# Weight products of cross-attention moved into the end of self-attention, first keys and values of self-attention handed over earlier

**Profile.** How to read it: one execution, slowest core, us unless ns; L and a number is a source line. 1 busy time by engine, 2 the same in 40 slices (tenths; PEclk the granted TensorE clock), 3 DMA queues, 4 the chain that set the end, 5 groups by cost and what they waited for, 6 DMA issues and landing times.

```text
span 2401.2 us, 36107 instructions
## 1 busy us (share of the span) xinstructions
PE 2173.5 (91%) x13420; PEld 1162.4 (48%) x13420; DVE 1944.3 (81%) x2251; ACT 1358.1 (57%) x2972; POOL 1434.0 (60%) x714
## 2 busy tenths in 40 slices
PE   8999989999988888888888888888887899999999
PEld 5666654575533333333333333333332466666457
DVE  5666657647699999999999999999999466665674
ACT  4554443434566766767667676666764454554433
POOL 2343322212489988889898898889887143333130
PEclk9999999999999999999999999999998899999999
DMA  3000001000100000000000000000000000000000
GB/s 130 1 1 1 1 5 52 1 1 1 73 31 1 1 4 5 14 1 1 3 5 14 1 1 4 5 3 1 1 10 5 1 1 1 1 1 1 0 1 18
DMA packets 9403, 24.17 MB, mean 10 GB/s; under 512 B 1361, under 2 KB 5809, under 8 KB 8209
## 3 DMA queue, kind: packets, MB, share of 16 engines
q1 hardware_dynamic: 9232, 21.87, 2.6%
HBM read 20.82 MB, written 1.05 MB: 9 GB/s over the span
## 4 chain that ended last, share of the span: by engine, by line
PE 48%; DVE 30%; issue 18%; ACT 2%; POOL 1%; DMA 0%; DVEq 0%; POOLq 0%
DVE ps L1255 14%; DVE arena L1260 8%; PE ps L347 6%; PE ps L364 6%; PE ps L388 5%; PE ps L375 5%; PE ps L632 4%; PE ps L1012 3%; PE ps L944 2%; PE ps L395 2%; PE ps L352 2%; PE ps L607 2%; DVE arena L701 2%; PE ps L595 2%; DVE arena L703 2%
## 5 line engine op out<-in xcount | busy, mean ns | idle before, releaser
L1368 POOL TENSOR_TENSOR arena<-arena 128x1280 f32<-128x1280 f32 x256 | 757.5, 2964 | 119.5 <-DVE arena L1260 119.5
L1260 DVE TENSOR_TENSOR_SCAN arena<-arena,ps 128x640 f32<-128x640 f32 x512 | 761.3, 1487 | 17.7
L1012 PE MATMUL ps<-arena,rep 32*128 32x320 f32 x2048 | 420.9, 487 | 152.2 <-DVE arena L1260 139.3
L1183 ACT ACTIVATE arena<-ps 128x638 f32<-128x638 f32 x512 | 358.5, 700 | 299.1 <-PE ps L1004 286.9
L556 POOL TENSOR_TENSOR arena<-arena 128x1024 f32<-128x1024 f32 x128 | 242.3, 1893 | 426.9 <-DVE arena L491 426.9
L1004 PE MATMUL ps<-arena,rate 32*128 32x320 f32 x2048 | 420.8, 487 | 0.0
L1255 DVE TENSOR_TENSOR ps<-ps,arena 128x640 f32<-128x640 f32 x512 | 415.0, 811 | 4.9 <-PE ps L1012 4.6
L450 ACT ACTIVATE arena<-ps,arena 128x256 f32<-128x256 f32 x512 | 235.5, 472 | 270.7 <-DVE arena L485 270.7
L267 DVE COPY arena<-ps 128x512 f32<-128x512 f32 x432 | 285.8, 685 | 116.8 <-PE ps L388 73.2
L1012 PEld LDWEIGHTS ps<-arena,rep 32*128 32x128 f32 x2048 | 156.6, 185 | 418.9 <-DVE arena L1260 336.0
L264 ACT ACTIVATE arena<-ps 128x512 f32<-128x512 f32 (+2 forms) x384 | 203.1, 530 | 224.2 <-PE ps L612 72.9
(11 more groups left out here) (167 smaller groups left out, 3374.8 us busy)
## 6 DMA issues: line engine op xcount, KB each, us to landing
bq<-in_bq SPq DMA_DIRECT2D x5, 1024.0 KB, 7.2
bo<-in_bo SPq DMA_DIRECT2D x3, 1024.0 KB, 13.4
m<-in_mtaps SPq DMA_DIRECT2D x4, 512.0 KB, 6.4
resid<-in_x SPq DMA_DIRECT2D x4, 256.0 KB, 4.2
wk<-in_wk SPq DMA_DIRECT2D x2, 512.0 KB, 4.2
wv<-in_wv SPq DMA_DIRECT2D x2, 512.0 KB, 7.2
wo<-in_wo SPq DMA_DIRECT2D x2, 512.0 KB, 8.1
wf<-in_wf SPq DMA_DIRECT2D x2, 512.0 KB, 9.2
```

Source lines behind the costliest of these rows:

```text
L1012: mm = nc.tensor.matmul(ps_u(n, k), rep[rows, q * 8:q * 8 + 8, :].rearrange("p e n -> p (e n)"), B["u"][rows, p, i, :], start=True, stop=True)
L1183: nc.scalar.activation(B["da"][:, n % DEEP, :, 1:SEQ], ps_dt_pair[:, :, 1:SEQ], ACT.Exp).then_inc(s["da"], 1)
L1260: nc.vector.tensor_tensor_scan(whole(B["h"], n % HDEEP), whole(B["da"], n % DEEP), ps_dbu(n), 0.0, ALU.mult, ALU.add).then_inc(s["h"], 1)
L1368: nc.gpsimd.tensor_tensor(both, both, B["csb"][:, p:p + 1, :].to_broadcast([P, 4, SEQ]), ALU.mult).then_inc(s["hc"], 2)
```

**Starting point.**

| what | before |
|---|---|
| median of 3 runs | 2402.15 us (2397.84 to 2402.24) |
| profiled execution | 2402.89 us, span 2401.2 us |
| TensorE busy | 2173.5 us (91%) |
| VectorE, ScalarE, GpSimd busy | 81%, 57%, 60% |
| first self-attention, first keys start | 19.15 us |
| last residual of it starts | 343.09 us |
| first scores of the cross-attention behind it start | 373.28 us |
| last self-attention, first keys start | 1894.34 us |
| its last residual starts | 2220.77 us |
| first scores of the cross-attention behind it start | 2250.97 us |
| scores of one step (L364), at 29.19 and at 40.10 us | 1.13 us |
| first keys of the first self-attention (L347) | 3.69 us |
| granted TensorE clock, mean | 0.985 |

**Reference program.**

```python
def attention(x, ctx, wq, wk, wv, wo, bo):   # 16 heads of 64
    q, k, v = x @ wq, ctx @ wk, ctx @ wv     # split in heads
    sim = einsum('bhid,bhjd->bhij', q, k) * scale
    out = einsum('bhij,bhjd->bhid', softmax(sim), v)
    return merge_heads(out) @ wo + bo

h = layer_norm(x, g1, b1); x = x + attention(h, h, ...)        # self
x = x + attention(layer_norm(x, g2, b2), context, ...)         # cross
x = x + geglu_ff(layer_norm(x, g3, b3))
```

**Modification.** Four weight-product units (`fold_unit`) are issued in the last two self steps and behind them, the other four between the fourth and the fifth key of cross-attention; their copies move with them. The norms of cross-attention and of the third norm wait per chunk for the residual instead of for the last one. At the start of self-attention VectorE's program interleaves norm chunks, weight copies and key copies, TensorE's first keys wait for the first chunk, and VectorE copies two of the first four value tiles in place of ScalarE. PSUM banks are renamed to suit, and `kx` of self-attention lies behind `p` in the arena. Block 1 keeps its order.

```diff
-        for n, fold_bank, kx_bank in (("cross0", 4, 4), ("cross1", 0, 0), ("cross3", 4, 4)):
-            ph[n].update(fold_bank=fold_bank, kx_bank=kx_bank, beside_front=n == "cross1")
+        for n in ("cross0", "cross1", "cross3"):
+            ph[n].update(groups=1 if n == "cross1" else PAIRS, beside_front=n == "cross1")
...
-            ph[n] = dict(k=4 * k, ready=(ln["done"], 4 * k + 4), bank=0 if n in ("ln02", "ln32") else 4, **ln)
+            ph[n] = dict(k=4 * k, ready=(ln["done"], 4 * k + 4), banks=(4, 5, 7, 6) if n in ("ln03", "ln33") else (4, 5, 6, 7), **ln)
...
+        def fold_unit(s, u):
+
+            per = HEADS * P // s["groups"]
+            a, b = (wk2, bq2) if u < 4 else (wv2, bo2)
+            a = a[:].rearrange("p g c -> p (g c)")
+            b = b[:].rearrange("p g c -> p (g c)")
+            n = min(per, BANK)
+            for at in range((u % 4) * BANK, (u % 4 + 1) * BANK, n):
+                g = at // per
+                mm = nc.tensor.matmul(ps[0:CTX_DIM, u % 4, at % BANK:at % BANK + n], a[:, g * CTX_DIM:(g + 1) * CTX_DIM], b[:, at:at + n], start=True, stop=True)
+            mm.then_inc(s["foldm_full"], 1)
+
+        def fold_tensor(pe, s, weights):
             pe.wait_ge(*weights)
-            per = HEADS * P // groups
             for u in range(UNITS):
-                a, b = (wk2, bq2) if u < 4 else (wv2, bo2)
-                a = a[:].rearrange("p g c -> p (g c)")
-                b = b[:].rearrange("p g c -> p (g c)")
                 if u >= 4:
                     pe.wait_ge(s["foldm_d"] if u % 2 else s["foldm_a"], s["folds"] + (u - 4) // 2 + 1)
-                n = min(per, BANK)
-                for at in range((u % 4) * BANK, (u % 4 + 1) * BANK, n):
-                    g = at // per
-                    mm = nc.tensor.matmul(ps[0:CTX_DIM, s["fold_bank"] + u % 4, at % BANK:at % BANK + n], a[:, g * CTX_DIM:(g + 1) * CTX_DIM], b[:, at:at + n], start=True, stop=True)
-                mm.then_inc(s["foldm_full"], 1)
+                fold_unit(s, u)
...
+        def ln_keys_vector(dve, lnp, g, b, s, scale):
+            fold_copy(dve, dve_copy, s, 1, scale)
+            fold_copy(dve, dve_copy, s, 3, scale)
+            ln_center(dve, lnp)
+            ln_scale(dve, lnp, 0, g, b)
+            ln_scale(dve, lnp, 1, g, b)
+            key_copy(dve, dve_copy, s, 1, s["kx_d"])
+            ln_scale(dve, lnp, 2, g, b)
+            key_copy(dve, dve_copy, s, 3, s["kx_d"])
+            ln_scale(dve, lnp, 3, g, b)
+            fold_copy(dve, dve_copy, s, 5, scale)
+            fold_copy(dve, dve_copy, s, 7, scale)
+            for h in range(5, HEADS, 2):
+                key_copy(dve, dve_copy, s, h, s["kx_d"])
+
+        def ln_keys_scalar(act, lnp, s, scale):
+            fold_copy(act, act_copy, s, 0, scale)
+            fold_copy(act, act_copy, s, 2, scale)
+            ln_scalar(act, lnp)
+            key_copy(act, act_copy, s, 0, s["kx_a"])
+            key_copy(act, act_copy, s, 2, s["kx_a"])
+            fold_copy(act, act_copy, s, 4, scale)
+            fold_copy(act, act_copy, s, 6, scale)
+            for h in range(4, HEADS, 2):
+                key_copy(act, act_copy, s, h, s["kx_a"])
+
+        def key_copy(eng, copy, s, h, signal):
+            eng.wait_ge(s["kx_full"], 2 * s["seqs"] + h + 1)
+            copy(cross_buffers(s)["kx"][:, h, :], ps[:, h % 4, :]).then_inc(signal, 1)
...
-            pe.wait_ge(s["fold_free"], (s["folds"] + WBANKS) // 2)
-            pe.wait_ge(s["fold_done"], (s["folds"] + WBANKS) // 2)
-            pe.wait_ge(*lnp["ready"])
...
+                if T == steps - 2:
+                    pe.wait_ge(s["exp"], T + 1)
+                    tail(0)
...
                 transposes(T)
+                if T == steps - 2:
+                    tail(1)
...
-            for k in range(4):
-                key(first, k, 4 + k)
+            pe.wait_ge(s["fold_free"], s["folds"] // 2 + 2)
+            pe.wait_ge(s["fold_done"], s["folds"] // 2 + 1)
+            pe.wait_ge(lnp["done"], lnp["k"] + 1)
+            for k, bank in enumerate((0, 1, 2, 4)):
+                key(first, k, bank)
             scores(first * STEPS)
+            pe.wait_ge(s["fold_done"], s["folds"] // 2 + 2)
+            pe.wait_ge(s["key_free"], first * STEPS + 3)
             for k in range(4, 6):
                 key(first, k, k - 2)
+            pe.wait_ge(*lnp["ready"])
+            pe.wait_ge(s["key_free"], first * STEPS + 4)
             for i in range(4):
-                if i != 1:
-                    pe.wait_ge(s["key_free"], first * STEPS + min(i + 1, 4))
                 value(first, i, 4 + i)
             pe.wait_ge(s["key_free"], first * STEPS + 6)
             scores(first * STEPS + 1)
             pe.wait_ge(s["value_free"], first * QUADS + 4)
             self_slots(s, slot)
+            tail(2)
             head_outputs(first + BATCH - 1, QUADS - 1)
+            tail(3)
...
             exps(first * STEPS + 1)
-            value(2)
-            value(3)
...
+            def first_value(i):
+                dve.wait_ge(s["value"], first * QUADS + i + 1)
+                dve_copy(v[:, first % 2, i // 2, (i % 2) * BANK:(i % 2 + 1) * BANK], ps[:, 4 + i, :]).then_inc(s["value_free"], 1)
...
+            ln_center(dve, lnp)
+            ln_scale(dve, lnp, 0, g, b)
+            if 1 in folds:
+                self_fold_copy(dve, dve_copy, s, 1, s["fold_done"])
+            ln_scale(dve, lnp, 1, g, b)
+            key(first, 0, 0)
+            key(first, 1, 1)
+            ln_scale(dve, lnp, 2, g, b)
+            self_fold_copy(dve, dve_copy, s, 3, s["fold_done"])
+            key(first, 2, 2)
+            ln_scale(dve, lnp, 3, g, b)
+            key(first, 3, 4)
             maxima(first * STEPS)
             for k in range(4, 6):
                 key(first, k, k - 2)
+            first_value(2)
+            first_value(3)
...
+            folded = (s["foldm_d"], s["foldm_a"])
+            copied = (s["kx_d"], s["kx_a"])
+            pe.wait_ge(s["foldm_a"], s["folds"] + UNITS // 4)
+            pe.wait_ge(s["foldm_d"], s["folds"] + UNITS // 4)
             for h in range(HEADS):
-                if h >= 4:
-                    pe.wait_ge(s["kx_a"] if h % 2 == 0 else s["kx_d"], s["seqs"] + (h - 4) // 2 + 1)
+                if h == 4 and not s["beside_front"]:
+                    for u in range(4, UNITS):
+                        pe.wait_ge(copied[(u + 1) % 2], s["seqs"] + (u - 4) // 2 + 1)
+                        fold_unit(s, u)
+                if 4 <= h < UNITS and not s["beside_front"]:
+                    pe.wait_ge(folded[(h + 1) % 2], s["folds"] + h // 2 + 1)
+                elif h >= 4:
+                    pe.wait_ge(copied[(h + 1) % 2], s["seqs"] + (h - 4) // 2 + 1)
                 at_key(h)
-                nc.tensor.matmul(ps[:, s["kx_bank"] + h % 4, :], m2[:, h, :], ctxT[:], start=True, stop=True).then_inc(s["kx_full"], 1)
-            pe.wait_ge(s["kx_a"], s["seqs"] + HEADS // 2)
-            pe.wait_ge(s["kx_d"], s["seqs"] + HEADS // 2)
...
                 for i in range(2):
+                    if b == 0 and t == 0:
+                        pe.wait_ge(s["kx_a"], s["seqs"] + 7 + i)
+                        pe.wait_ge(s["kx_d"], s["seqs"] + 4 + 4 * i)
...
+        def self_chunks(s):
+            return [(s["res"], (s["seqs"] + 2 * c + 2) * 2) for c in range(4)]
+
+        def cross_chunks(s):
+            return [(s["resid"], s["seqs"] + 2 * c + 3) for c in range(4)]
...
+            def tail0(u):
+                if u == 0:
+                    pe.wait_ge(ld["cross0"], 80)
+                fold_unit(cross0, u)
...
-            self_tensor(pe, self0, ph["ln01"], (ld["self0"], 32))
-            ln_tensor(pe, ph["ln02"], [self_done(self0)] * 4)
-            fold_tensor(pe, cross0, PAIRS, (ld["cross0"], 80))
+            self_tensor(pe, self0, ph["ln01"], (ld["self0"], 32), tail0)
+            ln_tensor(pe, ph["ln02"], self_chunks(self0))
             cross_tensor(pe, cross0, ph["ln02"]["ready"], xn_source)
-            ln_tensor(pe, ph["ln03"], [resid_done(cross0)] * 4)
-            fold_tensor(pe, cross1, 1, (ld["cross1"], 64))
+            ln_tensor(pe, ph["ln03"], cross_chunks(cross0))
```

More of the change, by code:

```diff
@@ L184, in ln_tensor @@
                 pe.wait_ge(*before[c])
-                nc.tensor.matmul(ps[:, s["bank"] + c, :], mean_w[:], tokens(2 * c, 2), start=True, stop=True).then_inc(s["mean"], 1)
+                nc.tensor.matmul(ps[:, s["banks"][c], :], mean_w[:], tokens(2 * c, 2), start=True, stop=True).then_inc(s["mean"], 1)
             for c in range(4):
                 pe.wait_ge(s["sq"], s["k"] + c + 1)
-                nc.tensor.matmul(ps[:, s["bank"] + c, :], mean_w[:], sq[:, c, :], start=True, stop=True).then_inc(s["var"], 1)
+                nc.tensor.matmul(ps[:, s["banks"][c], :], mean_w[:], sq[:, c, :], start=True, stop=True).then_inc(s["var"], 1)
         def ln_scalar(act, s):
@@ L196, in ln_scalar @@
                 act.wait_ge(s["var"], s["k"] + c + 1)
```

(94 more changed lines are left out.)

**Predicted.** Where the change acts, TensorE was taken to set the pace or wait for one copy. Joints 10, third norms 1, first start 6 and second start 9 sum to 26 us off 2402.15, giving 2376 us, range 2368 to 2390.

**Effect.** The edit saved 1.1% of the run time.

| | before | after |
|---|---|---|
| median (runs) | 2402.19 us (2397.84 to 2403.33, 4 runs) | 2374.3 us (2373.11 to 2375.26, 4 runs) |
| profiled execution's span | 2401.2 us | 2373.0 us |
| TensorE busy | 2173.5 us | 2168.3 us |

The ratio of the times is 0.9887, with a 95% interval of 0.987 to 0.9904: 27 us, or 1.1%, faster (the medians differ by 27.9 us). TensorE's busy time fell by 5.2 us only, so 23 of the 28 us of span are idle time that went. Most of the rest is, on balance, pieces that ran at full clock where they had run at half.

A forecast was written before the change was run, and what follows sets the result against it.

The forecast's parts named there:

- The joints: Joint of self- and cross-attention, twice: half the weight products hidden, two copy waits gone; about 5.0 us each, 10 in all.
- the price: End of self-attention: hidden weight products lengthen it by 0.6 us, of which the norm's start without a wait returns 0.5.
- The first start: Start of the first self-attention: VectorE copies two values ahead of the second exponentials; net about 6 us.
- The wait, put at about 1 us: Start of self-attention: TensorE's 4.26 us wait for ScalarE's value copies shrinks to about 1 us.
- The step that spoke of VectorE reaching its first maxima 1.2 us later: First self-attention: VectorE, waiting for keys among the norm's chunks, reaches the first maxima 1.2 us later, against the gain.
- The second start: Start of the second self-attention: keys, 6.53 us after 3.10 us of waiting, start 1.8 us earlier; about 9 us gained.
- The condition: Second start of self-attention: the gain of about 9 us holds if TensorE's clock stays up.
- The third norm: Third norm, twice: starts without waiting for the last residual; 0.5 us each, 1 us in all.
- That the loops keep the gain: Loops behind each start: they run in a fixed order bound by TensorE, so the gain should be kept.
- The way to a slower time: Starts and joints: VectorE stalls on keys inside the norm, TensorE's clock falls in new gaps; 2412 us, slower given 0.03.

**Why the prediction was right.**

Predicted were 2376 us (2368 to 2390) for the changed kernel; measured were 2374.3 us, from 2402.19 us. The main cause is TensorE's idle time, taken from its path at four places: at the two starts of self-attention (6.0 and 9.1 us in the trace) and at its two joints with cross-attention (5.85 us each, net). At the starts about half of the gain is the half clock that had followed the waits and is gone with them. With the two starts put back alone the kernel took 2391.9 us, and with the joints and the third norm put back alone 2388.7 us, both between the two.

- **The joints were put at 5.0 us each; 5.85 us were measured.** The forecast hid half of the weight products in idle times of self-attention's last steps and took two waits for copies off the path. The mechanism held: 32.21 us from the last projection to cross-attention's first maxima became 26.07 us in both joints. From the chains: 3.46 us of weight products off the path, 0.87 us of waiting ahead of the keys, 0.83 us behind them, 0.51 us for the residual ahead of the norm, and 0.50 us in the norm's and the keys' pieces (3.43 instead of 3.70, and 3.44 + 10.30 instead of 13.97). The last term wasn't in the sum: in the profile a batch of pieces that starts out of a wait is a little longer than one that follows on its predecessor. The other miss is the price: the hidden units were said to lengthen the self-attention by 0.6 us, and they lengthened it by 0.29 us. When the same four units of weight products were issued behind the last projection instead, each joint took 3.45 us more and the kernel 2379.8 us, so it is hiding that gains this part. The other terms of the joint are read from the two chains; no run puts them back one by one.
- **The first start was put at 6 us; 6.0 us were measured, and the copies of the values are most of it.** TensorE had waited 4.26 us for ScalarE, whose last two value copies stood behind the second exponentials, and the scores behind it had run at half clock (2.08 us against 1.13). With these two copies given back to ScalarE alone, the kernel took 2384.9 us, the wait was 4.27 us again and the scores 2.08 us, and each start lost 5.4 us. The wait, put at about 1 us, is now 1.46 us and for GpSimd. The keys per norm chunk, the other half of the changed start, are worth 0.6 us here: without them the stretch was as long (29.90 against 29.84 us), but only because the kernel's first norm piece, which the edit doesn't touch, took 5.47 us in that trace instead of 6.04. The step that spoke of VectorE reaching its first maxima 1.2 us later was oversized, 24.70 us against 23.95 is 0.75 us, and it cost nothing in the end, since the second scores started 0.66 us earlier than before (28.60 against 29.26 us). The 6 us were right as a size, but the terms written out don't add up to them: 3.3 us of the wait and 0.95 us under the scores, less 1.2 us, are 3 us. What was not written out is the half clock under two more groups of pieces (2.07 and 1.71 us against 1.13 and 1.09) and the keys, which start about 1 us earlier.
- **The second start was put at 9 us, if the clock stays up; 9.1 us were measured in both traces of the changed kernel.** There the keys per chunk count for more. They were to start 1.8 us earlier, and started 1.79 us earlier. With the first keys waiting for the whole norm again the stretch was 4.2 us longer, TensorE waited 3.10 us ahead of the keys and these took 6.64 us instead of 3.69. The condition was a real one. In two kernels with the same start, one with the old joints and one with the four units of weight products behind the last projection, the same keys behind the same idle time of 1.32 us took 5.38 us, and the gain was 8.0 us. That both traces of the changed kernel kept the clock up is luck as far as these runs show. The granted clock under the keys in the kernel before was 0.57 (1894 to 1901 us), so it was 1.2 GHz for most of that stretch and 2.4 GHz for the rest; in the changed one it was 1.00, which is 2.4 GHz. Over all runs the idle time of 1.32 us was followed by keys of 3.69 us in three traces and of 5.38 us in two. The Trainium skill says in "TensorE: Matmul & The Clock Gate", Part 1, of the first matmuls of a kernel that how many of them are slow depends on a phase that doesn't start with the kernel, so that one kernel shows different counts from run to run. The traces agree in so far as the kernel's first norm piece took 5.47 to 6.21 us in eight of them, and 6.04 and 6.21 us in two of the same kernel. That the same phase decides behind the 1.32 us is not shown.
- **The third norm, which no longer waits for the last residual, was put at 0.5 us each; about 0.9 us were measured in the last block.** Its cross-attention loop went from 95.16 to 94.58 us and the stretch behind it from 53.08 to 52.74 us. The first is the wait for the last residual, the second mostly pieces that follow on without a hole (the norm's first 3.45 instead of 3.71 us).
- **That the loops keep the gain held.** The self-attention loop took 302.90 us with the new start alone and 302.89 before, so a start that ends earlier moves everything behind it.
- **The way to a slower time did not come about.** VectorE was to stall on keys inside the norm, with TensorE's clock falling in the new holes. The holes at the starts of the changed kernel are 0.46 and 1.46 us, at the second start also 1.32 us, and in both of its traces the pieces behind them ran at full clock. At the joints there is no hole.

The terms of the traces are 15.1 us for the starts, 11.7 for the joints and 1.8 for the norms (0.9 for the first block taken from the last), 28.6 us in all, where 26 were forecast. Two half-clock pieces took 1.6 and 1.7 us back, and the middle of the kernel, from the third norm of the first block to the end of Mamba, was 2.9 us shorter beside the norm's share. That makes the 28.2 us between the two spans. The forecast's own shortfall is 2.5 us at joints and norms. That the half-clock pieces and the shorter middle, neither of which it had, nearly cancelled is luck.

Times of the single parts add up less well: the starts alone gave about 12.8 us and the joints alone 9.1, 22 us, where both together gave 27. In the touched stretches alone the starts gave 13.8 us and the joints 11.7. The traces put much of the rest in the middle, which took 1413.30 us before, 1416.22 us with the joints alone, and 1410.12 and 1406.07 us in the changed kernel. By the clock records of the traces TensorE was at half clock there for 61 us in the longest case (1416.22 us), 41 us in the shortest (1406.07 us) and 51 us in the kernel before. In the three traces in which ScalarE copies all first values the middle took 1412.8 to 1416.2 us, in the other five 1406.1 to 1410.2. Whether the changed order favours the clock there, or this is chance in a few executions, stays open.

**What to carry to other kernels.**

Look for the copy that stands behind a longer instruction on one engine while another engine has time; at a pipeline's start two such copies cost 5.4 us, half of it through the half clock behind the wait. Small independent products belong into the idle times of the last steps of a stage: four units of 0.86 us cost 0.29 us there and 3.45 us behind it. Wait per chunk for what the chunk needs, but expect a gain only where the wait is the last to end: the same edit gave 0.6 us at one start and 4.2 us at the other. Compare a stretch from an event behind which nothing but the edit differs: a first norm piece that was 0.57 us shorter by chance hid those 0.6 us.

**What the runs showed of the hardware.**

- A hole in TensorE's work can cost more than its length. After an idle time of 4.26 us three groups of pieces took 2.08, 2.07 and 1.71 us; at full clock the first two take 1.13 us each and the third 1.09. The granted clock of that stretch was 0.50, which is 1.2 GHz:

```profile
34.00:39.00 5.00, 4.41 (x15) 3.12 (x16) 1.52 (x2) 1.56 (x7) 0.00 (x0) 0.50 0.00 0
```

(the columns are the stretch, its length, busy time of PE, PEld, DVE, ACT and POOL, granted clock, DMA share, GB/s; kernel before.) The wait of 4.26 or 4.27 us stands at both starts in three traces, and the scores behind it took 2.08 us all six times. Behind 3.10 us of waiting the keys took 6.53 to 6.64 us in three traces of three; behind 1.32 us 3.69 us in three of five and 5.38 us in two; behind 1.00 us, at the first start, 3.69 us.

- Code that didn't change isn't equally long in each execution. The stretch from the third norm of block 0 to the end of Mamba took 1406.07 to 1416.22 us in eight traces of seven kernels, and 1410.12 and 1406.07 us in two of the same kernel, while the touched starts and joints of these two repeated within 0.2 us. The kernel's first norm piece took 5.47 to 6.21 us. A term of 5 us is read from its own stretch and not from the difference of two spans.
